# Second pass of a graph network kernel: one store of running sums per chunk cut into four

## The diff under test

The store of a chunk's running sums becomes four transfers of two columns (324 KB) each, and each waits only for its own columns' steps. The four stores of the hidden layer stand in pairs ahead of the first and the second of them, the loads of attributes ahead of the third. The waits on `rows2_out` count four transfers a chunk.

```diff
+QUARTERS = 4
...
-            def store_acts(g):
+            def store_acts(g, i0=0, i1=L):
 
                 a, c, _, _, ring, _, l0, layers = pass_of(g)
-                for i in range(layers):
+                for i in range(i0, min(i1, layers)):
                     sp.wait_ge(ya_sb, nth(g, i) + 1)
                     sp.dma_start(acts[l0 + i, c, :, :], ring[:, i, :]).then_inc(act_out[a][c % 2], 16)
...
             for c in range(CH):
-                if c + 3 < CH:
-                    load_nat(CH + c + 3)
-                if c + 1 < CH:
-                    store_acts(CH + c + 1)
-                sp.wait_ge(gat_steps, (c + 3) * K)
-                sp.dma_start(chunk_rows(rows2, c, WG), run2[:, c % 2, :, :]).then_inc(rows2_out[c % 2], 16)
+                for q in range(QUARTERS):
+                    if c + 1 < CH and q < 2:
+                        store_acts(CH + c + 1, 2 * q, 2 * q + 2)
+                    elif c + 3 < CH and q == 2:
+                        load_nat(CH + c + 3)
+                    lo, hi = q * K // QUARTERS, (q + 1) * K // QUARTERS
+                    sp.wait_ge(gat_steps, (c + 2) * K + hi)
+                    sp.dma_start(chunk_rows(rows2, c, WG)[:, lo:hi, :], run2[:, c % 2, lo:hi, :]).then_inc(rows2_out[c % 2], 16)
...
-                pool.wait_ge(rows2_out[b], 16 * uses(b, 2))
+                pool.wait_ge(rows2_out[b], 16 * QUARTERS * uses(b, 2))
...
-                    dve.wait_ge(rows2_out[c % 2], 16 * (c // 2))
+                    dve.wait_ge(rows2_out[c % 2], 16 * QUARTERS * (c // 2))
```

## What the kernel has to compute

```python
h = jnp.einsum('ni,hio->nho', x, W_att)
e = leaky_relu((h[src] * a_src).sum(-1) + (h[dst] * a_dst).sum(-1), 0.2)
alpha = _segment_softmax(e, dst, N)
out = jax.ops.segment_sum(alpha[:, :, None] * h[src], dst, num_segments=N).mean(axis=1)
glob = segment_sum(h[src], dst) / deg          # twice
...
for l in range(5):
    e = _leaky(edge_attr @ We1[l] + be1[l]) @ We2[l] + be2[l]
    msg = h[src] * e * dot_scale[l]
    agg = jax.ops.segment_sum(msg, dst, num_segments=n)
```

## The kernel as it stood

| | us |
|---|---|
| median of 3 runs | 8269.06 |
| lowest, highest | 8255.94, 8284.45 |
| the profiled execution's own time | 8289.75 |
| span of its profile | 8288.0 |
| mean granted TensorE clock, share of full speed | 0.758 |
| busy in the span: PE, DVE, POOL, ACT | 5483.3, 4961.4, 4442.3, 2506.8 |
| busy in 1500 to 2500 us: PE, DVE, POOL, ACT | 343.24, 634.78, 658.68, 577.23 |
| DMA share and rate in 1500 to 2500 us | 0.71, 243 GB/s |

### Its profile

The page is one execution under the profiler, slowest core; times in us unless marked ns, Lnnn a source line. Parts: engine busy times, 40 slices in busy tenths (PEclk is TensorE's granted clock), DMA queues, the critical chain, the costliest instruction groups (busy, mean ns, idle before and its releaser), DMA issues.

```text
span 8288.0 us, 121068 instructions
## 1 busy us (share of the span) xinstructions
PE 5483.3 (66%) x44420; PEld 4631.8 (56%) x44420; DVE 4961.4 (60%) x13079; ACT 2506.8 (30%) x5074; POOL 4442.3 (54%) x4427
## 2 busy tenths in 40 slices
PE   6666662333334678776787767777767877577776
PEld 4555541222222567665666666666656766566675
DVE  5554445665665566665666665666656666566665
ACT  3555542555554122221222221222212222122221
POOL 4544547666664455554555545555545555455554
PEclk8777775655555788886888877888878888688887
DMA  3332323776765222221222222222222222122222
GB/s 86 83 81 77 84 74 118 254 242 228 248 238 198 58 77 79 78 80 55 77 81 79 78 60 71 77 77 81 76 55 80 77 77 78 53 81 80 77 81 62
DMA packets 514420, 827.95 MB, mean 100 GB/s; under 512 B 115738, under 2 KB 222240, under 8 KB 500774
## 3 DMA queue, kind: packets, MB, share of 16 engines
q1 hardware_dynamic: 372854, 645.32, 23.1%
q0 software_dynamic: 140976, 174.89, 10.5%
HBM read 385.36 MB, written 434.48 MB: 99 GB/s over the span
## 4 chain that ended last, share of the span: by engine, by line
PE 57%; issue 21%; another core or an unknown queue 7%; DVE 6%; ACT 5%; DMA 2%; SPq 1%; POOL 1%; ACTq 0%; POOLq 0%; DVEq 0%
PE psum L1301 40%; PE psum L1315 7%; PE psum L1113 5%; ACT arena L880 2%; DVE arena L1639 1%; PE psum L1098 1%; DVE arena L1434 1%; DMA by_lane<-attr_last 1%; ACT arena L837 1%; PE psum L1088 1%; ACT arena L813 1%; PE psum L1260 1%; ACT arena L841 0%; PE psum L1074 0%
## 5 line engine op out<-in xcount | busy, mean ns | idle before, releaser
L667 POOL DMA_INDIRECT gring<-tableh,src_i x2778 | 2793.1, 1005 | 2517.0 <-DVE psum L1749 1464.3
L1301 PE MATMUL psum<-penalty,arena 125*128 125x192 bf16 x25240 | 2881.8, 265 | 866.6 <-issue 854.1
L1301 PEld LDWEIGHTS psum<-penalty,arena 125*128 125x128 bf16 x25240 | 2328.9, 105 | 1246.6 <-issue 1195.2
L667 POOL DMA_INDIRECT gring<-table,src_i x1414 | 1426.9, 1009 | 1052.4 <-issue 410.1
L1704 DVE TENSOR_SCALAR arena<-dst_f,node_id 125x640 bf16<-125x640 f16 x5060 | 1663.3, 382 | 0.1
L1743 DVE TENSOR_REDUCE gring<-psum 128x128 f32<-128x384 f32 x505 | 330.0, 653 | 1928.8 <-PE psum L1301 1527.7
L942 ACT COPY psum<-diag 128x512 f32<-128x512 f32 x505 | 297.5, 590 | 2744.5 <-DVE psum L1749 2516.2
L952 ACT COPY run<-by_lane 128x512 f32<-128x512 f32 x505 | 570.7, 1130 | 1375.8 <-DVE by_lane L1766 942.5
L1315 PE MATMUL psum<-arena 128*128 128x128 f32 x4040 | 709.9, 325 | 134.0 <-issue 89.8
L1434 DVE SCALAR_TENSOR_TENSOR arena<-psum,be_c,arena 128x512 f32<-128x512 f32 x505 | 377.3, 747 | 614.1 <-ACT arena L813 457.5
L1315 PEld LDWEIGHTS psum<-arena 128*128 128x128 f32 x4040 | 639.0, 236 | 164.0 <-issue 162.0
(11 more groups left out here) (256 smaller groups left out, 5240.0 us busy)
## 6 DMA issues: line engine op xcount, KB each, us to landing
rows<-arena SPq DMA_DIRECT2D x101, 1296.0 KB
acts<-arena SPq DMA_DIRECT2D x505, 256.0 KB
arena<-acts SPq DMA_DIRECT2D x505, 256.0 KB
rowsg<-run SPq DMA_DIRECT2D x505, 256.0 KB
gring<-tableh,src_i POOLq DMA_INDIRECT x2778
rows<-run SPq DMA_DIRECT2D x101, 256.0 KB
dst_f<-pe_src SPq DMA_DIRECT2D x253, 93.8 KB
gring<-table,src_i POOLq DMA_INDIRECT x1414
```

The lines of the kernel that those rows point to most:

```text
L667: pool.indirect_dma_start(ring[:, s, k, :], None, table, bass.IndirectOffsetOnAxis(ap=src_i[:, c * K + k:c * K + k + 1], axis=0))\
L1301: ins = mm(found(n)[:, m, :], hot_at(n // 2, j)[:, at:at + P], parts[:, j, :, :].rearrange("q a f -> q (a f)"), start=(j == 0), stop=(j == ...
```

## Forecast, written ahead of the run

The prediction took ScalarE's wait for landing transfers to stretch each second-pass chunk, with gathers as the 10.7 us floor. Winning 0.7 us a chunk over 101 chunks, 71 us, gave 8198 us, range 8085 to 8295 us.

## On the chip

Change in run time: +0.78%.

The changed kernel takes 8342.06 us (median of 14 runs, 8315.41 to 8366.15), the kernel before 8277.9 us (14 runs, 8231.12 to 8314.28). The ratio is 1.0078, 95% interval [1.0056, 1.01]: slower by 64 us. The forecast was 8198 us.

The account below looks back on a forecast made before the run.

Parts of the forecast that it names:

- A chunk takes 12.55 us and no engine fills it: Second pass: 101 chunks take about 1270 us; steps fill 4.4 us of each, GpSimd's gathers with their gaps 10.7 us.
- What stretches the chunk is ScalarE's wait, ended by landing transfers, and the quarters shrink it: Second pass, ahead of the hidden layer: ScalarE waits 3.9 us a chunk, read as landing transfers; expected gain 0.7 us a chunk.
- the 1296 KB lump: Store of running sums at a chunk's end: 3.7 us at 351 GB/s, ahead of the attributes and the next hidden layer.
- the 71 us that were expected of a smaller lump: Second pass: a quarter of the up to 2.8 us sooner landing, 0.7 us a chunk, times 101 chunks.
- Three more issues a chunk on SyncE are off the path: Second pass, SyncE: cutting the store adds three issues a chunk, claimed to be off the path, with bytes unchanged.
- Attributes and hidden layer come later by a quarter's 0.9 us on a path that goes through them, 91 us: Second pass, each chunk: 101 x 0.9 us lost, ending at 8360 us; slower by over 0.3% had chance 0.16.
- TensorE's 350.1 us of waiting for attributes: Second pass, TensorE: its wait for attributes in the profiled 1100 us, taken to run partly beside ScalarE's wait.

## Afterwards

### Why the prediction was wrong

**The main cause.** In the changed kernel the attribute load stands behind the hidden-layer stores and behind two quarters (648 KB) of running sums. That closes a loop once a chunk: hidden-layer steps on VectorE, their stores and the quarters on SyncE, attribute load, transposes and matmuls on TensorE, ScalarE, next hidden-layer steps. It takes 13.24 us, which is the whole chunk. With all the running sums behind the attributes it takes 12.15 us with a whole store (same chip) and 12.36 us with four quarters (another, slower chip), and these two kernels are faster than the kernel before by 0.4% and 0.5%. So the two quarters ahead of the attributes cost 0.9 to 1.1 us a chunk: about 0.4 to 0.5 us on the attributes' issue and 0.5 us on their landing (0.37 and 0.50 against the four quarters behind, 0.53 and 0.55 against the whole store). On the second chip alone, putting 648 KB ahead of the attributes made the loop 1.20 us longer and the kernel 125 us slower. Counted against the kernel before, a period of 12.62 us grew to 13.24, and 101 x 0.62 = 63 us, where the pass grew by 60.5 us and the median by 64 us.

The Trainium skill, page "DMA: Bandwidth & Descriptors", section "Queues, rings and completion order", says that on each DMA engine the descriptors of one row's ring are taken in ring order. The landings agree as far as they go: from issue to use the attributes took 3.58 and 3.63 us with no running sums of their own chunk ahead, 4.13 us behind two quarters, 4.27 us behind three, and 4.45 us behind a half that left directly ahead of them. No run separates this order from plain sharing of the DMA engines.

**"A chunk takes 12.55 us and no engine fills it":** right. The place of the loss is the second pass, and no instruction there became slower.

**"What stretches the chunk is ScalarE's wait, ended by landing transfers, and the quarters shrink it":** this is the step that failed. That wait, 340.3 us in 1100 us, doesn't come from the 1296 KB lump. With quarters that left early and the attributes in their old place it was 390.6 us, with the store only cut 317.3 us, and both kernels took the time of the kernel before (ratios 0.9998 and 0.9994). With the attributes late it was 7.0 us even behind a whole store. So the wait goes with the place of the attribute load, and of the 71 us that were expected of a smaller lump nothing was won. The trace also shows what ended the wait, see below: a signal of TensorE, not a transfer.

**"Three more issues a chunk on SyncE are off the path":** wrong in the place where they were put. Four issues at the chunk's end cost nothing (ratio 0.9994). The issue of the second quarter, 0.5 to 0.6 us ahead of the attributes, lies on the loop.

**"Attributes and hidden layer come later by a quarter's 0.9 us on a path that goes through them, 91 us":** named as the strongest way to the other side, and the path is the one that was hit. The attributes came 0.9 to 1.1 us later than with nothing ahead of them. That this is so near 0.9 us is partly luck: the 0.9 us was the time of one quarter's bytes, and what was measured is about half a later issue and half a longer landing behind two quarters. The end was 8342 us and not 8360, since late attributes without quarters ahead are by themselves 0.4% faster than the kernel before. The path got a small chance because TensorE's 350.1 us of waiting for attributes were taken to run partly beside ScalarE's wait. 66 waits of 5.3 us said that attributes arrived no earlier than needed, though the load was then issued 8.0 us earlier (2.49 us ahead of the hidden layer's first step, against 5.55 us behind it).

**What stays open** is why the wait of ScalarE that the profile puts down to something remote (340.3 us in 48 waits) came about in the kernel before. The timeline of the kernel before:

```profile
2043.51 3.77 PE L1098 MATMUL psum<-by_lane,mask_x 64*128 64x256 f32 x16 [0.77 <-issue]
...
2052.84 0.69 ACT L813 ACTIVATE arena<-psum,be_leak 128x512 f32<-128x512 f32 x1 [5.19 <-issue]
...
2054.34 11.71 SPq L476 DMA_DIRECT2D acts<-arena  x4
...
2061.99 1.27 ACT L813 ACTIVATE arena<-psum,be_leak 128x512 f32<-128x512 f32 x2 [8.46 <-remote]
```

The matmuls that ScalarE reads end at 2047.28 by the profile's modelled ends. ScalarE takes the first of the four layers at 2052.84 and the next only at 2061.99, while from 2056 to 2060 us the DMA engines are at a share of 0.20 and TensorE does nothing. The wait for old stores of the hidden layer has the same threshold for both, so it was over at 2052.84. What is left is TensorE's own signal, and the trace's records of semaphore updates say so: in all 48 of these waits, the last update of a semaphore that ScalarE waits for is one of TensorE's signal for these matmuls. Here it stands at 2061.86 us, 14.6 us behind the matmuls' recorded end. Of the updates of this signal that are recorded in 1400 to 2500 us, 55 of 125 come over 1 us behind the recorded end of their matmuls in the kernel before, the latest 22.9 us behind; in the changed kernel none of 64 is more than 0.03 us behind. So why ScalarE waited is known as far as TensorE's late signal. Why the signals come late, or whether the matmuls' recorded times are at fault, isn't shown by any run here. The kernels in which TensorE has to wait for attributes right ahead of those matmuls have almost none of ScalarE's remote wait (0 to 21 us).

### What to carry to other kernels

When a transfer that some engine waits for shares an issuing queue with bulk stores, count what stands between its last release and its issue, and what bytes leave just ahead of it: here 648 KB cost a load of 128 KB 0.9 to 1.1 us a chunk. Before a store is cut so that it starts earlier, look for a wait that is shown to end with that store. Here there was none, and its pieces only got in front of something that was needed sooner. Before a load is moved later, see how long its user already waits for it, and change the place of the load and the size of the store in separate steps, as together they hide what each did: here the later load alone gained 0.4%, and the quarters ahead of it lost more than that.

### What the runs showed of the hardware

- Cutting a store of 1296 KB, with packets of 10368 bytes, into four of 324 KB with packets of 2592 bytes changed nothing that can be measured at a DMA share of 0.7 (ratio 0.9994 [0.997, 1.0019]).
- A kernel with later loads was faster by 0.4% (ratio 0.9961 [0.9937, 0.9985]): ScalarE's irregular waits, 340.3 us in 1100 us and up to 19.1 us each, fell to 7.0 us when TensorE waited for its loads in nearly every chunk (87 waits). Why is open.
- In the kernel before, 55 of 125 recorded updates of a signal raised by TensorE's matmuls came over 1 us behind the matmuls' recorded end, up to 22.9 us. In the changed kernel none of 64 came over 0.03 us behind it.
- The kernel before took 8283.4 us on one chip and 8761.64 us on another, 5.8% more. The profiled runs of the experiments had a mean granted TensorE clock of 0.753 to 0.757 of full speed on the first and of 0.727 to 0.732 on the second. The second pass isn't where the chips differ most: outside it the profiled executions took 7003 to 7031 us on the first and 7455 to 7461 us on the second.
